# Last attention of a four-layer block: two terms of the reciprocal's correction handed to the value products for three heads in four

## The chip, the cores and the metric

One Trainium2 chip, all 8 cores, each with four of the 32 sequences of 256 tokens and 128 features. The metric is the device time of the slowest core, in microseconds (us). TensorE is PE in the profile, VectorE DVE, ScalarE ACT, GpSimd POOL.

## The reference, cut to what matters

The program runs four layers, each an attention between two feed-forward blocks. Only the last attention (L3) is touched:

```python
qkv = x @ w_qkv + b_qkv                      # 16 heads of 8 features
q = elu(q) + 1; k = elu(k) + 1
attn_num   = einsum('bhid,bhjd->bhij', rope(q), rope(k))
attn_denom = einsum('bhid,bhjd->bhij', q, k)
attn_weights = attn_num / attn_denom         # 256 x 256 for each head, element by element
out = einsum('bhij,bhjd->bhid', attn_weights, v)
return out @ w_out + b_out
```

## The kernel before, in words

`att3` (from L1710) does this attention with a hand-written program for each engine; semaphores (`Signal`) order them. It takes the core's NB = 4 sequences in four turns, one after the other. A turn has 16 heads, taken as 8 pairs (`p` = 0 to 7, `e` = 0, 1); heads are numbered through all turns as n, 64 in all. Keys lie on the partitions in N = 2 halves (`j`), so one head's 256 x 256 weights are a tile of 128 x 512 f32.

The division is a reciprocal by logarithm and exponential with one Newton step. For each head:

- PE writes the denominators into one of four PSUM banks and the numerators into one of two (`products`, L2055 to L2060, the matmul is L2059): 2 + 2 matmuls for a head, with bf16 parts of q and k on 72 rows that are read back from memory by SyncE's DMA queue.
- ACT: `inv` = exp(-ln(den)) (L1994, L1998).
- DVE: `miss` = den * inv (L1828), and `w` = num * inv (L1835).
- The correction w * (2 - miss). For even heads DVE does it in one instruction, (miss - 2) * w (L1838). For odd heads ACT first subtracts two (`correct`, L1984) and POOL multiplies (L1879). Both give the negative weights; the values are stored negated (`values_in`, scalar -1.0).
- PE multiplies by the values (`values`, L2086 to L2097, the matmul is L2095): two f32 matmuls for a head (j = 0, 1) with 32 weight columns each, so a head uses one 32-column group of the array and the two heads of a pair use two different groups. The eight heads' sums go into one bank by groups.

A f32 matmul stands in the trace as two records, so `values` of a pair is 8 records.

The order on PE, written by hand in `turn`: numerators of pair p, values of pair p-2, denominators of pair p+2, then side work by p: outputs of the turn before and the transposes of tokens (p = 2), projection (p = 3, L2042), the rotation's swap of features (p = 6, L2047), projection of values (p = 7, L2053). Numerators wait for both `w` of the pair before; denominators for the pair's banks, that is `miss` two pairs back; values for `w_dve` and `w_pool`.

DVE's order in a pair: two `miss`, two `w`, the correction of the even head, then side work: statistics of the layer norm (p = 0), its application (p = 1, L351), adding the output (p = 2), the rotation's sine product (p = 6, L1797, `turn_swapped`, which waits for PE's swap), the values (p = 0). POOL has its correction and then bias, features, cosine, sum of the rotation, and what is left of the bf16 splits. A `miss` buffer (four of them) is written again only when its correction has been read; a `w` buffer (six) when `values` three pairs back is done.

Of the kernel before, what the change touches and what calls it, by code (L numbers as in the profile page):

```python
# [1710 lines left out]
def att3(nc, g, NB, pre, handed):  # L1711
# [5 lines left out]
    N, GROUPS, MEMBERS, PAIRS, DEN, PARTS = 2, 4, 4, HEADS // 2, 4, 3  # L1717
    ROWS9 = PARTS * PARTS * DK
    VCOL = (MEMBERS + 1) * DK
    with ExitStack() as ctx:  # L1720
# [12 lines left out]
        v = sb(pre + "v", [P, 2, N, HEADS * VCOL])  # L1733
# [3 lines left out]
        two = sb(pre + "two", [P, 1])  # L1737
# [8 lines left out]
        den_ps, num_ps, w_used, w_dve, w_pool, fixed = (Signal(nc, pre + n, PAIRS) for n in ("den_ps", "num_ps", "w_used", "w_dve", "w_pool", "fixed"))  # L1746
# [8 lines left out]
        def head(p, e):  # L1755

            return (2 * p + e) % GROUPS, p // 2

# [30 lines left out]
        with nc.Block() as block:  # L1789
            @block.vector  # L1790
            def _(dve):
# [25 lines left out]
                def turn(t, nxt):  # L1817
                    for p in range(PAIRS):
                        for e in range(2):
                            n = t * HEADS + 2 * p + e  # L1820
                            dve.wait_ge(inverted.sem, inverted.at(t, 2 * p + e + 1))

                            if n >= 4:
                                if e == 0:
                                    dve.wait_ge(w_dve.sem, n // 2 - 1)
                                else:
                                    dve.wait_ge(w_pool.sem, n // 2 - 1)
                            dve.tensor_tensor(miss[:, n % 4, :], den_b[n % DEN][:, :], inv[:, n % 4, :], ALU.mult).then_inc(missed.sem, 1)  # L1828
                        dve.wait_ge(num_ps.sem, num_ps.at(t, p + 1))
                        for e in range(2):  # L1830
                            n = t * HEADS + 2 * p + e

                            if n >= 6 and e == 0:
                                dve.wait_ge(w_used.sem, n // 2 - 2)
                            dve.tensor_tensor(flat(w[:, n % 6]), num_b[e][:, :], inv[:, n % 4, :], ALU.mult).then_inc(roughed.sem, 1)  # L1835
# [21 lines left out]
                dve.memset(two[:, :], -2.0).then_inc(s["cleared"].sem, 1)  # L1857
# [9 lines left out]
                dve.wait_ge(s["cleared"].sem, 2)  # L1867
# [79 lines left out]
            def _(act):  # L1947
# [33 lines left out]
                def correct(n):  # L1981

                    act.wait_ge(missed.sem, n + 1)
                    act.activation(miss[:, n % 4, :], miss[:, n % 4, :], ACT.Identity, bias=two[:, 0:1]).then_inc(fixed.sem, 1)  # L1984

                def turn(t, nxt):
                    for p in range(PAIRS):
# [11 lines left out]
                        if t * PAIRS + p >= 1:  # L1999
                            correct(t * HEADS + 2 * p - 1)  # L2000
# [31 lines left out]
                act.wait_ge(s["cleared"].sem, 2)  # L2032
                each_turn(act, NB, turn)
                correct(NB * HEADS - 1)
# [3 lines left out]
            def _(pe):  # L2038
# [44 lines left out]
                def values(t, p):  # L2083
                    n = t * PAIRS + p
                    pe.wait_ge(w_dve.sem, n + 1)
                    pe.wait_ge(w_pool.sem, n + 1)  # L2086
# [4 lines left out]
                    for j in range(N):  # L2091
                        for e in range(2):
# [3 lines left out]
                                             start=(m == 0 and j == 0), stop=(m == MEMBERS - 1 and j == N - 1))  # L2096
# [55 lines left out]
                pe.wait_ge(s["cleared"].sem, 2)  # L2152
# [390 lines left out]
```

## Time and profile before

| what | value |
|---|---|
| median of 3 runs | 832.86 us (830.14 to 834.37) |
| the profiled execution, its own time | 833.01 us |
| its span on the slowest core (core 3) | 831.1 us |
| spans of the eight cores | 819.4 to 831.1 us |
| granted clock of TensorE, cores | 0.869 to 0.887 |
| PE, DVE, ACT, POOL busy over the span | 81%, 59%, 39%, 25% |

A page of the profile gives busy times by engine and by slice; queries give groups of instructions by line, the order of time, and sums over chosen stretches. Busy time of an engine is the union of its records, so overlapping records count once. The granted clock (PEclk) is a share of 2.4 GHz; a stretch at 0.5 ran at 1.2 GHz.

### The profile page before, as it was taken

Reading aid. Unit: us, or ns where it says so; the run is one execution under the profiler, and the core shown is the slowest. Engines: PE = TensorE matmul, PEld = TensorE weight load, DVE = VectorE, ACT = ScalarE, POOL = GpSimd, SP = SyncE. Lnnn points to the kernel's source line nnn. Section 1 sums busy time; section 2 is a strip of 40 time slices with the busy share of each in tenths; the row PEclk is TensorE's granted clock in tenths of the full one; section 3 lists DMA queues with packets and bytes.
Section 4 is the critical chain, followed back from the end, with each engine's and each line's share of the span. In section 5 each row is a group of like instructions: output and inputs, shape, how many; then the busy total and the mean of one; then the engine's idle time right before and its main releaser. Section 6 shows DMA issues by size and latency. Waiting matters only on the chain. (4 is left out here: it accounts for less than half of the span.)

```text
span 831.1 us, 16313 instructions; the slowest of 8 cores (819.4 to 831.1 us)
## 1 busy us (share of the span) xinstructions
PE 672.6 (81%) x6600; PEld 447.3 (54%) x6600; DVE 487.9 (59%) x1113; ACT 322.6 (39%) x677; POOL 206.3 (25%) x179
## 2 busy tenths in 40 slices
PE   3599999756779898989897988759898358787777
PEld 2377767535647676767675545634565124333334
DVE  5376757457534353434254774446657268989955
ACT  1066656500035353434000322313231459588641
POOL 1223014106101010101000423003240245665430
PEclk9999999955899999999577999869999557689779
DMA  3710000000000000000000000000000232223200
GB/s 105 229 59 3 2 2 3 1 8 32 1 2 3 3 3 2 2 2 3 2 1 0 1 1 0 1 0 1 2 0 1 60 111 87 96 90 103 65 1 25
DMA packets 16234, 23.06 MB, mean 28 GB/s; under 512 B 1776, under 2 KB 12400, under 8 KB 16032
## 3 DMA queue, kind: packets, MB, share of 16 engines
q1 hardware_dynamic: 15104, 21.50, 8.6%
q8 instruction: 52, 0.85, 0.4%
q10 hardware_dynamic: 1056, 0.52, 0.2%
q14 instruction: 22, 0.18, 0.1%
HBM read 18.35 MB, written 3.67 MB: 26 GB/s over the span
## 5 line engine op out<-in xcount | busy, mean ns | idle before, releaser
L2059 PE MATMUL bank<-att_q_rows,att_k_rows 72*128 72x256 bf16 x256 | 48.9, 330 | 33.8 <-DVE att_miss L1828 18.0
L962 POOL TENSOR_TENSOR ffn_hid<-ffn_hid,ffn_share 128x512 f32<-128x512 f32 x32 | 40.7, 1270 | 111.3 <-DVE ffn_hid L922 111.2
L976 ACT ACTIVATE ffn_th<-bank 128x512 f32<-128x512 f32 x36 | 21.6, 599 | 103.7 <-PE bank L1026 103.7
L2059 PEld LDWEIGHTS bank<-att_q_rows,att_k_rows 72*128 72x128 bf16 x256 | 24.5, 112 | 65.8 <-DVE att_miss L1828 22.0
L1531 ACT ACTIVATE att_prob<-bank,att_low 128x256 f32<-128x256 f32 x128 | 50.2, 476 | 23.3 <-DVE att_low L1421 20.4
L1879 POOL TENSOR_TENSOR att_w<-att_miss,att_w 128x512 f32<-128x512 f32 x32 | 45.0, 1407 | 57.2 <-ACT att_miss L1984 34.1
L843 PE MATMUL bank<-wt,ffn_own 128*128 128x128 f32 x256 | 47.5, 352 | 14.0 <-DVE ffn_own L765 14.0
L1421 DVE TENSOR_REDUCE att_low<-bank 128x4 f32<-128x1024 f32 x32 | 39.2, 1224 | 27.7 <-PE bank L1608 27.6
L843 PEld LDWEIGHTS bank<-wt,ffn_own 128*128 128x128 f32 x256 | 42.6, 255 | 21.0 <-DVE ffn_own L765 18.4
L920 DVE SCALAR_TENSOR_TENSOR ffn_hid<-ffn_th,bank 128x512 f32<-128x512 f32 x36 | 24.6, 684 | 43.2 <-ACT ffn_th L976 43.1
L2276 POOL TENSOR_TENSOR att_moved<-att_masked,att_low 128x408 f32<-128x408 f32 x16 | 13.9, 868 | 141.5 <-DVE att_low L2227 141.5
L1007 PEld LDWEIGHTS bank<-wd,ffn_hid 128*128 128x128 f32 x288 | 37.7, 194 | 15.5 <-issue 13.9
L2095 PE MATMUL bank<-att_w,att_v 128*32 128x256 f32 x256 | 43.3, 470 | 2.8 <-POOL att_w L1879 1.5
L1835 DVE TENSOR_TENSOR att_w<-bank,att_inv 128x512 f32<-128x512 f32 x64 | 41.0, 684 | 6.3 <-PE bank L2059 6.3
L417 ACT COPY ffn_xT<-bank 128x512 f32<-128x512 f32 x16 | 9.4, 587 | 87.1 <-PE bank L376 63.2
L1828 DVE TENSOR_TENSOR att_miss<-bank,att_inv 128x512 f32<-128x512 f32 x64 | 41.1, 684 | 3.2 <-ACT att_inv L1998 3.2
L1602 PE MATMUL bank<-att_k,att_q_heads 64*64 64x256 f32 x512 | 41.1, 398 | 1.2 <-issue 1.0
L376 PE MATMUL bank<-const,xn 128*128 128x128 f32 x68 | 17.2, 357 | 28.0 <-DVE xn L351 16.2
L2410 PE MATMUL bank<-mix,prob_spread 128*102 128x128 f32 x256 | 33.1, 285 | 7.5 <-DVE prob_spread L2247 7.5
L1007 PE MATMUL bank<-wd,ffn_hid 128*128 128x128 f32 x288 | 38.6, 279 | 0.6 <-DVE ffn_hid L922 0.3
L1025 PE MATMUL bank<-ffn_xT,wg 128*128 128x512 f32 x64 | 37.5, 669 | 0.0
L1994 ACT ACTIVATE att_inv<-bank 128x512 f32<-128x512 f32 x64 | 34.7, 599 | 6.5 <-PE bank L2059 5.9
(320 smaller groups left out, 1490.5 us busy)
## 6 DMA issues: line engine op xcount, KB each, us to landing
att_q_rows<-parts_dram SPq DMA_DIRECT2D x48, 96.0 KB
att_k_rows<-parts_dram SPq DMA_DIRECT2D x48, 96.0 KB
parts_dram<-att_parts SPq DMA_DIRECT2D x8, 384.0 KB, 3.2
wqkv<-in_L_attn_w_qkv_dram SPq DMA_DIRECT2D x1, 1536.0 KB, 11.3
const<-in_const_dram SPq DMA_DIRECT2D x1, 588.0 KB, 5.1
wd<-in_L_ffn_Wd_dram SPq DMA_DIRECT2D x1, 576.0 KB, 8.7
ffn_raw_int<-in_ffn_w_dram SPq DMA_DIRECT2D x1, 576.0 KB, 4.4
x_all<-in_L_attn_x_dram ACTq DMA_DIRECT2D x2, 256.0 KB, 5.1
```

The costliest lines, as they stand in the source:

```text
L843: last = pe.matmul(acc[:, k * P:(k + 1) * P], own[:, e % OWN, k * P:(k + 1) * P], g["wt"][:, WE1 + e, :], start=(e == 0 and k == 0), stop= ...
L962: pool.tensor_tensor(h, h, share[:, j % 2, :], ALU.mult).then_inc(hid_ready.sem, 1)
L1007: last = pe.matmul(acc[:, k * P:(k + 1) * P], hid[:, j % HID, k * P:(k + 1) * P], g["wd2"][:, j, :], start=(j == 0 and k == 0), stop=(j == ...
L1025: pe.matmul(gb[j % 2][:, :], wg, xT[:, t, :], start=True, stop=True)
L1421: dve.tensor_reduce(low[:, u % 2, :], unit_b[u % 2].rearrange("p half two c -> p (half two) c"), AX.X, ALU.max, negate=True).then_inc(low_ ...
L1531: last = act.activation(prob[:, u % 2, two, half, :], unit_b[u % 2][:, half, two, :], ACT.Exp, bias=low[:, u % 2, 2 * half + two:2 * half ...
L1602: pe.matmul(unit_b[u % 2][cols, half, two, :], q_heads[rows, t % 2, 4 * u + 2 * two + m, :, :].rearrange("p h i -> p (h i)"), k[rows, t % ...
L1828: dve.tensor_tensor(miss[:, n % 4, :], den_b[n % DEN][:, :], inv[:, n % 4, :], ALU.mult).then_inc(missed.sem, 1)
L1835: dve.tensor_tensor(flat(w[:, n % 6]), num_b[e][:, :], inv[:, n % 4, :], ALU.mult).then_inc(roughed.sem, 1)
L1879: pool.tensor_tensor(flat(w[:, n % 6]), miss[:, n % 4, :], flat(w[:, n % 6]), ALU.mult).then_inc(w_pool.sem, 1)
L2059: last = pe.matmul(banks[e][:, j * S:(j + 1) * S], k_rows[:, kind, 2 * p + e, j * P:(j + 1) * P], q_rows[:, kind, 2 * p + e, :], start=Tru ...
L2095: last = pe.matmul(o_b[32 * grp:32 * grp + 32, 0:S], v[:, t % 2, j, at:at + 32], w[:, (2 * n + e) % 6, j, :], start=(m == 0 and j == 0), s ...
```

## The change

Three heads in four (`in_two(n)`: n % 4 != 0) no longer form w * (miss - 2). For them DVE writes `miss` times -0.5 and `w` times -2, each in one scalar_tensor_tensor instruction in place of a tensor_tensor; POOL multiplies the two into a tile of its own, `w_fix` (four places); and PE multiplies the values by `w` and by `w_fix` and sums both in PSUM: -2w + w*miss is the same sum. The other heads (n % 4 = 0) keep DVE's correction. ACT's `correct` and its constant tile go.

Counts: corrections on DVE 32 to 16, on POOL 32 to 48, on ACT 32 to 0; value matmuls 128 to 224 (256 to 448 records). POOL now waits for `w_used` before it writes a place of `w_fix` again; before it waited for ACT's `fixed`.

```diff
-        two = sb(pre + "two", [P, 1])
+        w_fix = sb(pre + "w_fix", [P, 4, N, S])
...
+        def in_two(n):
+            return n % 4 != 0
+        def by_pool(n):
+            return n - (n + 3) // 4
...
                             if n >= 4:
-                                if e == 0:
-                                    dve.wait_ge(w_dve.sem, n // 2 - 1)
+                                if in_two(n):
+                                    dve.wait_ge(w_pool.sem, by_pool(n - 3))
                                 else:
-                                    dve.wait_ge(w_pool.sem, n // 2 - 1)
-                            dve.tensor_tensor(miss[:, n % 4, :], den_b[n % DEN][:, :], inv[:, n % 4, :], ALU.mult).then_inc(missed.sem, 1)
+                                    dve.wait_ge(w_dve.sem, n // 4)
+                            if in_two(n):
+                                dve.scalar_tensor_tensor(out=miss[:, n % 4, :], in0=den_b[n % DEN][:, :], scalar=-0.5, in1=inv[:, n % 4, :],
+                                                         op0=ALU.mult, op1=ALU.mult).then_inc(missed.sem, 1)
+                            else:
+                                dve.tensor_tensor(miss[:, n % 4, :], den_b[n % DEN][:, :], inv[:, n % 4, :], ALU.mult).then_inc(missed.sem, 1)
...
+                            if in_two(n):
+                                dve.scalar_tensor_tensor(out=flat(w[:, n % 6]), in0=num_b[e][:, :], scalar=-2.0, in1=inv[:, n % 4, :],
+                                                         op0=ALU.mult, op1=ALU.mult).then_inc(roughed.sem, 1)
...
-                        dve.wait_ge(roughed.sem, n + 1)
-                        dve.scalar_tensor_tensor(out=flat(w[:, n % 6]), in0=miss[:, n % 4, :], scalar=2.0, in1=flat(w[:, n % 6]),
-                                                 op0=ALU.subtract, op1=ALU.mult).then_inc(w_dve.sem, 1)
+                        if not in_two(n):
+                            dve.wait_ge(roughed.sem, n + 1)
+                            dve.scalar_tensor_tensor(out=flat(w[:, n % 6]), in0=miss[:, n % 4, :], scalar=2.0, in1=flat(w[:, n % 6]),
+                                                     op0=ALU.subtract, op1=ALU.mult).then_inc(w_dve.sem, 1)
...
-                        n = t * HEADS + 2 * p + 1
-                        pool.wait_ge(roughed.sem, n + 1)
-                        pool.wait_ge(fixed.sem, n // 2 + 1)
-                        pool.tensor_tensor(flat(w[:, n % 6]), miss[:, n % 4, :], flat(w[:, n % 6]), ALU.mult).then_inc(w_pool.sem, 1)
+                        for e in range(2):
+                            n = t * HEADS + 2 * p + e
+                            if not in_two(n):
+                                continue
+                            place = by_pool(n)
+                            pool.wait_ge(roughed.sem, n + 1)
+                            if place >= 4:
+                                back = n - 5 if in_two(n - 5) and by_pool(n - 5) == place - 4 else n - 6
+                                pool.wait_ge(w_used.sem, back // 2 + 1)
+                            pool.tensor_tensor(flat(w_fix[:, place % 4]), miss[:, n % 4, :], flat(w[:, n % 6]), ALU.mult).then_inc(w_pool.sem, 1)
...
-                def correct(n):
-                    act.wait_ge(missed.sem, n + 1)
-                    act.activation(miss[:, n % 4, :], miss[:, n % 4, :], ACT.Identity, bias=two[:, 0:1]).then_inc(fixed.sem, 1)
...
-                    pe.wait_ge(w_dve.sem, n + 1)
-                    pe.wait_ge(w_pool.sem, n + 1)
+                    pe.wait_ge(w_dve.sem, n // 2 + 1)
+                    pe.wait_ge(w_pool.sem, by_pool(2 * n + 2))
...
+                            if in_two(2 * n + e):
+                                last = pe.matmul(o_b[32 * grp:32 * grp + 32, 0:S], v[:, t % 2, j, at:at + 32], w_fix[:, by_pool(2 * n + e) % 4, j, :],
+                                                 start=False, stop=(m == MEMBERS - 1 and j == N - 1))
```

The startup wait for DVE's constant goes as well.

## Rows read from the trace of the kernel before

**Rows 1.** The four turns as stretches; columns: us, busy of each engine, PEclk, DMA.

```profile
core 3: us, PE busy (x) PEld busy (x) DVE busy (x) ACT busy (x) POOL busy (x), PEclk, DMA share, GB/s
676.03:708.51 32.48, 25.21 (x132) 11.71 (x132) 29.07 (x53) 25.19 (x49) 20.54 (x16) 0.70 0.33 101
708.51:744.96 36.45, 27.79 (x144) 13.38 (x144) 30.74 (x56) 26.43 (x51) 21.86 (x18) 0.72 0.28 87
744.96:772.41 27.45, 19.64 (x136) 9.78 (x136) 26.23 (x45) 22.59 (x43) 16.91 (x14) 0.94 0.36 110
772.41:802.00 29.59, 21.75 (x127) 10.50 (x128) 26.49 (x54) 17.87 (x33) 13.76 (x10) 0.76 0.09 29
```

**Rows 2.** Groups by line over 660 to 805 us: busy, mean ns, idle before.

```profile
L2059 PE MATMUL bank<-att_q_rows,att_k_rows 72*128 72x256 bf16 x256 | 48.9, 330 | 33.8 <-DVE att_miss L1828 18.0 <-DVE att_w L1835 8.2 <-DMA att_k_rows<-parts_dram 7.0
L1879 POOL TENSOR_TENSOR att_w<-att_miss,att_w 128x512 f32<-128x512 f32 x32 | 45.0, 1407 | 57.2 <-ACT att_miss L1984 34.1 <-DVE att_w L1835 23.2
L2095 PE MATMUL bank<-att_w,att_v 128*32 128x256 f32 x256 | 43.3, 470 | 2.8 <-POOL att_w L1879 1.5 <-ACT att_oT L1979 1.4
L1828 DVE TENSOR_TENSOR att_miss<-bank,att_inv 128x512 f32<-128x512 f32 x64 | 41.1, 684 | 3.2 <-ACT att_inv L1998 3.2
...
L1838 DVE SCALAR_TENSOR_TENSOR att_w<-att_miss,att_w 128x512 f32<-128x512 f32 x32 | 23.8, 743 | 0.0
L1984 ACT ACTIVATE att_miss<-att_miss,att_two 128x512 f32<-128x512 f32 x32 | 23.3, 728 | 9.5 <-DVE att_miss L1828 9.5
```

**Rows 3.** PE in order of time, third turn: start, us, what, [idle before].

```profile
760.59 0.61 PE L2059 MATMUL bank<-att_q_rows,att_k_rows 72*128 72x256 bf16 x4 [0.59 <-DVE att_w L1835]
...
763.59 0.61 PE L2059 MATMUL bank<-att_q_rows,att_k_rows 72*128 72x256 bf16 x4 [0.59 <-DVE att_w L1835]
...
766.11 1.07 PE L2059 MATMUL bank<-att_q_rows,att_k_rows 72*128 72x256 bf16 x8 [0.93 <-DMA att_k_rows<-parts_dram]
767.12 1.06 PE L2095 MATMUL bank<-att_w,att_v 128*32 128x256 f32 x8
...
770.84 1.06 PE L2095 MATMUL bank<-att_w,att_v 128*32 128x256 f32 x8
771.83 1.35 PE L2059 MATMUL bank<-att_q_rows,att_k_rows 72*128 72x256 bf16 x8
```

**Rows 4.** PE in order of time, second turn, pair 6 and the swap.

```profile
733.37 1.03 PE L2059 MATMUL bank<-att_q_rows,att_k_rows 72*128 72x256 bf16 x4 [0.58 <-DVE att_w L1835]
734.34 1.92 PE L2095 MATMUL bank<-att_w,att_v 128*32 128x256 f32 x8
736.19 1.03 PE L2059 MATMUL bank<-att_q_rows,att_k_rows 72*128 72x256 bf16 x4
737.02 1.92 PE L2047 MATMUL bank<-att_feat,const 128*128 128x512 f32 x2
```

**Rows 5.** Two stretches, columns as in rows 1.

```profile
714.00:726.00 12.00, 10.01 (x43) 5.00 (x42) 11.30 (x18) 6.89 (x14) 5.80 (x5) 0.50 0.23 68
...
757.00:773.00 16.00, 11.71 (x89) 5.82 (x88) 16.00 (x27) 15.50 (x31) 10.15 (x9) 1.00 0.41 127
```

**Rows 6.** The page's groups: a scalar_tensor_tensor on DVE that reads PSUM.

```profile
L920 DVE SCALAR_TENSOR_TENSOR ffn_hid<-ffn_th,bank 128x512 f32<-128x512 f32 x36 | 24.6, 684 | 43.2 <-ACT ffn_th L976 43.1
```

**Rows 7.** The page's groups: 32-column matmuls of the second attention (`scores` of att1).

```profile
L2399 PE MATMUL bank<-att_k,q_spread 128*32 128x51 f32 x2048 | 29.4, 210 | 6.3 <-issue 3.5 <-DVE att_masked L2224 2.7
```

**Rows 8.** DVE in order of time, second turn: pairs 1 and 5, and pair 6's rotation.

```profile
714.73 0.69 DVE L1838 SCALAR_TENSOR_TENSOR att_w<-att_miss,att_w 128x512 f32<-128x512 f32 x1
715.33 2.41 DVE L351 TENSOR_SCALAR xn<-x_all,att_mean,att_rstd 128x128 f32<-128x128 f32 x2
...
733.23 0.68 DVE L1838 SCALAR_TENSOR_TENSOR att_w<-att_miss,att_w 128x512 f32<-128x512 f32 x1
...
738.97 0.69 DVE L1797 TENSOR_TENSOR att_rot<-bank,const 128x512 f32<-128x512 f32 x1 [2.06 <-PE bank L2047]
```

**Rows 9.** PE in order of time: the start of the second turn, and the last values.

```profile
713.68 1.04 PE L2059 MATMUL bank<-att_q_rows,att_k_rows 72*128 72x256 bf16 x4 [3.43 <-DVE att_miss L1828]
...
800.83 1.92 PE L2095 MATMUL bank<-att_w,att_v 128*32 128x256 f32 x8 [0.81 <-POOL att_w L1879]
```

More of the change, by code:

```diff
@@ L1745, in att3 @@
         store = g["parts_dram"]
-        den_ps, num_ps, w_used, w_dve, w_pool, fixed = (Signal(nc, pre + n, PAIRS) for n in ("den_ps", "num_ps", "w_used", "w_dve", "w_pool", "fixed"))
+        den_ps, num_ps, w_used, w_dve, w_pool = (Signal(nc, pre + n, PAIRS) for n in ("den_ps", "num_ps", "w_used", "w_dve", "w_pool"))
         logged, inverted, missed, roughed = (Signal(nc, pre + n, HEADS) for n in ("logged", "inverted", "missed", "roughed"))
@@ L1834, in turn @@
                                 dve.wait_ge(w_used.sem, n // 2 - 2)
-                            dve.tensor_tensor(flat(w[:, n % 6]), num_b[e][:, :], inv[:, n % 4, :], ALU.mult).then_inc(roughed.sem, 1)
+                            if in_two(n):
+                                dve.scalar_tensor_tensor(out=flat(w[:, n % 6]), in0=num_b[e][:, :], scalar=-2.0, in1=inv[:, n % 4, :],
+                                                         op0=ALU.mult, op1=ALU.mult).then_inc(roughed.sem, 1)
+                            else:
+                                dve.tensor_tensor(flat(w[:, n % 6]), num_b[e][:, :], inv[:, n % 4, :], ALU.mult).then_inc(roughed.sem, 1)
                         n = t * HEADS + 2 * p
-                        dve.wait_ge(roughed.sem, n + 1)
-                        dve.scalar_tensor_tensor(out=flat(w[:, n % 6]), in0=miss[:, n % 4, :], scalar=2.0, in1=flat(w[:, n % 6]),
-                                                 op0=ALU.subtract, op1=ALU.mult).then_inc(w_dve.sem, 1)
+                        if not in_two(n):
+                            dve.wait_ge(roughed.sem, n + 1)
+                            dve.scalar_tensor_tensor(out=flat(w[:, n % 6]), in0=miss[:, n % 4, :], scalar=2.0, in1=flat(w[:, n % 6]),
+                                                     op0=ALU.subtract, op1=ALU.mult).then_inc(w_dve.sem, 1)
                         if p == 2 and t >= 1:
@@ L1855, in turn @@
                             values_in(t)
-                dve.memset(two[:, :], -2.0).then_inc(s["cleared"].sem, 1)
                 features(dve, 0)
@@ L1866, in _ @@
                 turn_swapped(1)
-                dve.wait_ge(s["cleared"].sem, 2)
+                dve.wait_ge(s["cleared"].sem, 1)
                 values_in(0)
@@ L2095, in values @@
                             last = pe.matmul(o_b[32 * grp:32 * grp + 32, 0:S], v[:, t % 2, j, at:at + 32], w[:, (2 * n + e) % 6, j, :],
-                                             start=(m == 0 and j == 0), stop=(m == MEMBERS - 1 and j == N - 1))
+                                             start=(m == 0 and j == 0), stop=(m == MEMBERS - 1 and j == N - 1 and not in_two(2 * n + e)))
+                            if in_two(2 * n + e):
+                                last = pe.matmul(o_b[32 * grp:32 * grp + 32, 0:S], v[:, t % 2, j, at:at + 32], w_fix[:, by_pool(2 * n + e) % 4, j, :],
+                                                 start=False, stop=(m == MEMBERS - 1 and j == N - 1))
                     last.then_inc(w_used.sem, 1)
@@ L2151, in _ @@
                 denominators(0, 1)
-                pe.wait_ge(s["cleared"].sem, 2)
                 project_values(0)
```

4 lines of the change are left out of this document (removed).

## The prediction

> **What bounds the kernel now.** I read the stretches of the four turns first, then the groups by line, then the order of time on PE and on DVE. In the stretches [rows 1] DVE is busy 112.5 of 126.0 us, PE 94.4 (20 to 28 in a turn), ACT 92.1, POOL 73.1: this attention hangs on DVE, with 13.5 us in which it waits. PE has 31.6 us of idle time, but at a granted clock of only 0.70 to 0.76 in three of the four turns. The groups [rows 2] say what DVE does: 64 `miss`, 64 `w` of the same kind, 32 corrections of 743 ns. PE's idle time before L2059 ends mostly on DVE's `miss` and `w`, POOL's before L1879 on ACT's subtraction; L2095 waits for almost nothing.
>
> The order of time in the third turn [rows 3] shows the undisturbed rhythm: numerators at 760.59 and 763.59, so 3.0 us a pair, which is DVE's five instructions at 0.6 us from start to start; PE idles 0.59 us before each numerators. How fast could PE go alone? Where it waited for nothing, eight products took 766.11 to 767.12 = 1.01 us, and one `values` 770.84 to 771.83 = 0.99: 2.00 us a pair. At the low clock [rows 4] it is 0.97 + 1.85 + 0.83 = 3.65. Both clocks last for long [rows 5]: 0.50 (1.2 GHz) from 714 to 726 us, 1.00 (2.4 GHz) from 757 to 773. The clock fell around PE's wait of 3.43 us at the start of the second turn [rows 9].
>
> **The change part by part.**
>
> DVE: 16 corrections go, in odd pairs (even pairs hold n % 4 = 0). At 0.6 us from start to start that is 9.6 us; at their mean of 743 ns [rows 2], 11.9. The new `miss` and `w` are scalar_tensor_tensor with an operand in PSUM instead of tensor_tensor: 684 ns [rows 6] against 684 [rows 2], so nothing. DVE then needs 3.0 us in even pairs, 2.4 in odd ones, 2.7 on average.
>
> ACT: 32 subtractions go, 23.3 us [rows 2]. ACT was 92 of 126 us busy, and nothing but POOL waited for them; covered by DVE's rhythm, worth 0 to -1.4. I take 0.
>
> POOL: 48 products for 32. At 1.3 us each (45.0 / 32 = 1.41 is the mean with DVE's correction beside it [rows 2]) 16 more are 20 to 23 us, 73 becomes about 95 of 126. In an odd pair POOL has two in a row, 2.6 to 2.8 us in a rhythm of 2.9, with its side work on top in some pairs. The chain from `w` to POOL loses ACT's step and its wait, and `values` comes a whole pair later, which hides 2.6 us. Queued behind a late product on POOL are the splits and the rotation's sum; who waits for them are ACT's casts. 0 in the likeliest case.
>
> PE: 96 more matmuls, 192 records. The length of `values` is set by the fuller column group. Before, each head's group had four records; now a corrected-in-two head has eight, and every pair has at least one such head. What is the price of a record? Going from the full to the half clock lengthened `values` by 1.85 - 0.99 = 0.86 us [rows 3, 4], which is therefore its clock-bound part at 2.4 GHz: four records of a group, 0.215 each. Four more add 0.86 us a pair at the full clock, 1.71 at the half: 2.86 and 5.36 us a pair, or 27.5 and 55 us over 32 pairs. The bounds: nothing below 0.86, as the records of one group can't overlap; above, in strict order, see the third rival.
>
> So at the full clock PE (2.86) becomes the slower of the two by a little, and at the half clock (5.36) it is far the slower. The 9.6 us of DVE can't be collected where PE is next. Step by step, against this execution's 833.0:
>
> - (a) undisturbed pairs, a dozen of them at 3.0: to 2.86, -0.13 each, -1.6.
> - (b) the norm's application in pair 1, three times, 2.41 us on DVE [rows 8]: DVE is last, the correction is gone, -0.6 each, -1.8.
> - (c) the rotation's sine product waits 2.06 us for the swap; from numerators to it 733.37 to 738.97 = 5.6 us at the half clock [rows 4, 8], in two turns. At the full clock 5.6 shrinks to 2.0 (pair work, with its `values`) + 1.1 (half of the swap's 1.9 and a tail) + 0.86 = 4.0: -1.6 each, -3.2. At the half clock +1.7 each.
> - (d) pairs 2 to 5 of the second turn, 714.73 to 733.23 = 18.5 us [rows 8], mostly at the half clock: with the full clock back earlier, -1.1.
> - (e) pairs with side work on PE (projections, outputs, tokens: four records of 0.1 to 0.2 us each) have PE at 3.3 to 3.7; where DVE had covered it, +0.3 in five or so, +1.6.
> - (f) first turn's start at the half clock, `values` of pairs 0 and 1: +1.1.
> - (g) the end: nothing hides the last `values` (POOL is waited for 0.81 us [rows 9]); +0.86 for it, and heads 62 and 63 are both POOL's now, some +0.8 more; +1.7 (3 at the half clock).
>
> Sum: -1.6 - 1.8 - 3.2 - 1.1 + 1.6 + 1.1 + 1.7 = -3.3, or **830** us. The profiled execution, 833.01, stands 0.15 above the median of the runs, so the same number serves for both. With every term at its other end for this case (ACT's -1.4, (a) to (d) a third larger, (e) to (g) halved) it is -9, with PE's gaps less well filled +1, badly filled +5.
>
> **The rivals.**
>
> *The low clock stays (slower).* At a mean clock of 0.70, 0.72, 0.94 and 0.76 [rows 1], some 45% of the time before ran at 1.2 GHz. From 714 to 733 us PE was 83% busy [rows 5], so about 3 us of 18.5 were free, and four `values` bring 6.8 more: +3.7 to +6.8 in these pairs; the fourth turn's first pairs are alike but fewer, +3; the swaps +3.4; start and end +4; less (a) and (b). All of it would be +12; as PE would idle less, and the full clock stood where PE kept an even rhythm [rows 5], I count half, +6: 839. It decides from the point where a pair at the half clock takes PE 5.4 us and DVE 3.0. For it: the clock stayed low for 12 us at 83% busy. Against: PE's wait at a turn's start, 3.43 us, shrinks by the 0.86 to 1.7 us of the values before it.
>
> *DVE's relief goes through (faster).* If the fall of the clock at the turns' starts is gone altogether, DVE's 9.6 us and PE's time at the low clock are both given back: -8 to -11, 823. For it: the third turn, at 0.94, took 27.5 us against 32.5 and 36.4 of the others [rows 1]. Against: 2.86 a pair on PE.
>
> *The matmuls keep strict order.* In program order a head's four records (two of `w`, two of `w_fix`) stand together, then those of the other group. If a record couldn't start before the one ahead of it in the program had started, three in four would run alone: an odd pair would need 13 steps of 0.215 and an even one 9, for 5 if that order ruled today as well, +1.7 and +0.86, on average 3.3 us a pair on PE: +0.43 over the 2.86 for each of 32 pairs, +14 on the 830, 844. The second attention speaks against it [rows 7]: there too four records in a row go to one group before the next group's turn comes, and 2048 records took 29.4 us, 14 ns each, while 51 columns at 0.215 us for 256 are 43 ns. Three ran at once, and strict order would allow 1.3. The Trainium skill has this rule, in "TensorE: Matmul & The Clock Gate", section "The mechanism": matmuls start and end in program order, without reordering, though tiles overlap. By that rule the rival's time would hold; the row of the second attention does not bear it out [rows 7].
>
> *POOL is late.* In pair 7 it has two products, cosine and rotation sum, some 5.5 us in a rhythm of 3.3. If the lateness reaches the next pair's `miss` or `values`, 1 to 3 us a turn for three turns, 833 to 839. Before, POOL was 60% busy [rows 1], now 75%.
>
> *The change doesn't do what it says:* PE's added records hide, with no effect on its length. The records of a group can't be hidden behind each other, so I give it no more than 0.02, near 829.
>
> **How the numbers follow.** What a measurement here can tell from no change is 0.5%, 4.2 us. Likeliest case, mixed clock with PE next: 0.50, from 824 to 838, of which 0.20 lies below 828.7 and 0.05 above 837. DVE's relief through: 0.17. Low clock: 0.21, of which 0.18 is slower by over 0.5%. POOL late: 0.06, of which 0.02 slower. Strict order: 0.04. No effect on PE: 0.02. Faster 0.20 + 0.17 = 0.37; slower 0.18 + 0.05 + 0.02 + 0.04 = 0.29; the same 0.34. The range runs from 822 (the relief case without its last us) to 841 (the low clock a little above its price); strict order, the lowest end and the full low-clock sum are left out.
>
> **What the profile after would show.** 448 value records, no ACT line for the subtraction, 48 products on POOL. Undisturbed, `values` to the next products takes 1.85 us at 2.4 GHz (2.8 and 1.9 in turn would mean strict order), and the numerators come 2.9 us apart with no wait before them, in place of 0.59. The odd pairs on DVE show a gap of some 0.5 us that ends on PE. Granted clock of the turns above 0.75 speaks for the sum, below 0.70 for the first rival. DVE busy falls from 112.5 to about 102. POOL's name at the end of DVE's or PE's waits in pairs 0 and 1 would show the fourth rival. The forecast is wrong if the third turn gets longer, or if pair 1 does not lose its 0.6 us.

## The result, and the profile after

The changed kernel takes 820.64 us (median of 4 runs, 820.03 to 821.88) where the kernel before took 831.89 (median of 4): a ratio of 0.9875, 95% interval 0.9849 to 0.9900, so 1.25% faster (the medians are 11 us apart, a quotient of 0.9865, inside the interval). The prediction was 830 with a range of 822 to 841: the result lies below the range, nearest to the rival "DVE's relief goes through" (823), which had a chance of 0.17. Some executions of every kernel are several per cent longer at a lower granted clock on one die; all ratios here leave them out, the medians of the table below do not.

The profiled execution took 820.06 us. Its slowest core is core 0 (818.1 us); I read core 3, the one read before, which fell from 831.1 to 817.0. First its stretches: the whole of this attention (first `miss` to the end of the last output product), then its second and third turn from `miss` to `miss`.

```profile
core 3: us, PE busy (x) PEld busy (x) DVE busy (x) ACT busy (x) POOL busy (x), PEclk, DMA share, GB/s
664.89:791.14 126.25, 105.26 (x744) 56.73 (x744) 106.38 (x190) 77.19 (x152) 91.31 (x72) 0.92 0.29 89
698.84:731.36 32.52, 28.03 (x195) 15.07 (x193) 29.08 (x52) 21.54 (x44) 26.16 (x22) 0.95 0.31 98
731.36:758.33 26.97, 23.34 (x179) 12.64 (x177) 23.66 (x41) 17.85 (x35) 23.13 (x19) 1.00 0.39 114
```

The same three stretches of the kernel before, cut at the same landmarks:

```profile
669.37:804.50 135.13, 98.23 (x552) 47.34 (x552) 115.01 (x206) 96.47 (x185) 73.07 (x56) 0.75 0.27 83
706.12:742.56 36.44, 27.78 (x147) 13.37 (x144) 30.73 (x55) 26.42 (x53) 21.85 (x18) 0.72 0.27 85
742.56:770.01 27.45, 19.37 (x135) 9.48 (x132) 26.23 (x44) 22.68 (x45) 18.07 (x15) 0.94 0.37 112
```

Two columns tell most of it. The attention is 8.9 us shorter, and the granted clock rose from 0.75 to 0.92. The gain sits where the clock had been low: 3.9 us in the second turn (0.72 to 0.95), 0.5 in the third (0.94 to 1.00), and 2.8 and 1.7 in the first and the fourth. DVE lost 8.6 us of work (9.6 to 11.9 were counted) and POOL gained 18.2 (20 to 23).

The groups by line on core 3, which answer to [rows 2]:

```profile
L1904 POOL TENSOR_TENSOR att_w_fix<-att_miss,att_w 128x512 f32<-128x512 f32 x48 | 65.6, 1382 | 31.3 <-DVE att_w L1850 31.3
L2111 PE MATMUL bank<-att_w,att_v 128*32 128x256 f32 x256 | 46.1, 401 | 2.1 <-POOL att_w_fix L1904 1.3 <-ACT att_oT L2004 0.8
L2075 PE MATMUL bank<-att_q_rows,att_k_rows 72*128 72x256 bf16 x256 | 40.2, 292 | 19.3 <-DVE att_miss L1839 9.2 <-DMA att_k_rows<-parts_dram 5.7 <-DVE att_w L1850 4.3
L2114 PE MATMUL bank<-att_w_fix,att_v 128*32 128x256 f32 x192 | 39.9, 387 | 0.0
...
L1839 DVE SCALAR_TENSOR_TENSOR att_miss<-bank,att_inv 128x512 f32<-128x512 f32 x48 | 31.3, 680 | 5.2 <-ACT att_inv L2018 5.2
...
L1857 DVE SCALAR_TENSOR_TENSOR att_w<-att_miss,att_w 128x512 f32<-128x512 f32 x16 | 13.5, 842 | 0.0
```

The products' records, untouched by the change, took 330 ns on average before and 292 now, as more of them ran at 2.4 GHz. The new form of `miss` takes 680 ns, as the old. PE waits 19.3 us before the products where it waited 33.8. POOL's product no longer waits for ACT.

PE in order of time in the third turn, at the full clock, answering to [rows 3] (L2111 is `w`, L2114 `w_fix`, L2075 the products):

```profile
752.77 1.05 PE L2075 MATMUL bank<-att_q_rows,att_k_rows 72*128 72x256 bf16 x8
753.75 0.83 PE L2111 MATMUL bank<-att_w,att_v 128*32 128x256 f32 x5
...
755.60 1.05 PE L2075 MATMUL bank<-att_q_rows,att_k_rows 72*128 72x256 bf16 x8
756.58 0.63 PE L2111 MATMUL bank<-att_w,att_v 128*32 128x256 f32 x4
757.03 0.61 PE L2114 MATMUL bank<-att_w_fix,att_v 128*32 128x256 f32 x4
757.47 0.62 PE L2111 MATMUL bank<-att_w,att_v 128*32 128x256 f32 x4
757.90 0.62 PE L2114 MATMUL bank<-att_w_fix,att_v 128*32 128x256 f32 x4
758.46 0.61 PE L2075 MATMUL bank<-att_q_rows,att_k_rows 72*128 72x256 bf16 x4
```

`values` takes 753.75 to 755.60 = 1.85 us in an even pair and 756.58 to 758.46 = 1.88 in an odd one, and a pair takes 2.83 with no wait before the products. The price of the added records (0.86 us a pair, 2.86 in all) was right, and strict order (1.9 and 2.8 in turn) is excluded. The rows of the odd pair show it directly: in the program the first head's two `w` records are followed by its two of `w_fix`, but the four `w` records of both heads start before the first of `w_fix`.

PE where the second turn begins, answering to [rows 9]:

```profile
707.17 0.61 PE L2075 MATMUL bank<-att_q_rows,att_k_rows 72*128 72x256 bf16 x4 [2.80 <-DVE att_miss L1839]
...
709.26 1.49 PE L2111 MATMUL bank<-att_w,att_v 128*32 128x256 f32 x5
...
712.39 0.61 PE L2075 MATMUL bank<-att_q_rows,att_k_rows 72*128 72x256 bf16 x4
...
714.77 0.63 PE L2111 MATMUL bank<-att_w,att_v 128*32 128x256 f32 x4
```

The wait is still 2.80 us (3.43 before) and the clock still falls: at 709.26 the records run at 1.2 GHz. But at 712.39 four products take 0.61 us, which is 2.4 GHz again, and so it stays at 714.77. Before, the stretch from 714 to 726 us was at 0.50 throughout [rows 5]. The clock's fall wasn't avoided; its return came much sooner.

### The profile page after: what moved, and what is told of

Same layout as the page of the kernel before. It is cut to its first block and busy times, and to the rows that moved or that the text cites. A ratio compares the mean times of both kernels' runs of the same rounds, so it can differ in the third digit from the quotient of the medians.

```text
span 818.1 us, 16674 instructions; the slowest of 8 cores (810.9 to 818.1 us)
## 1 busy us (share of the span) xinstructions
PE 675.4 (83%) x6792; PEld 453.2 (55%) x6792; DVE 478.2 (58%) x1096; ACT 303.5 (37%) x645; POOL 224.7 (27%) x195
## 5 line engine op out<-in xcount | busy, mean ns | idle before, releaser
L1904 POOL TENSOR_TENSOR att_w_fix<-att_miss,att_w 128x512 f32<-128x512 f32 x48 | 65.6, 1382 | 33.3 <-DVE att_w L1850 33.3
L843 PE MATMUL bank<-wt,ffn_own 128*128 128x128 f32 x256 | 45.5, 343 | 13.7 <-DVE ffn_own L765 13.7
L2075 PE MATMUL bank<-att_q_rows,att_k_rows 72*128 72x256 bf16 x256 | 41.1, 296 | 18.8 <-DVE att_miss L1839 9.2
L1421 DVE TENSOR_REDUCE att_low<-bank 128x4 f32<-128x1024 f32 x32 | 39.2, 1224 | 28.8 <-PE bank L1608 28.7
L843 PEld LDWEIGHTS bank<-wt,ffn_own 128*128 128x128 f32 x256 | 41.2, 248 | 19.5 <-DVE ffn_own L765 18.2
L2111 PE MATMUL bank<-att_w,att_v 128*32 128x256 f32 x256 | 47.4, 409 | 2.1 <-POOL att_w_fix L1904 1.3
L2075 PEld LDWEIGHTS bank<-att_q_rows,att_k_rows 72*128 72x128 bf16 x256 | 22.9, 103 | 41.7 <-DVE att_miss L1839 12.8
L2114 PE MATMUL bank<-att_w_fix,att_v 128*32 128x256 f32 x192 | 40.4, 390 | 0.0
L2428 PE MATMUL bank<-mix,prob_spread 128*102 128x128 f32 x256 | 32.8, 283 | 7.7 <-DVE prob_spread L2265 7.7
L2018 ACT ACTIVATE att_inv<-att_inv 128x512 f32<-128x512 f32 x64 | 37.0, 637 | 0.0
```

Of the source, the lines that this page charges most:

```text
L843: last = pe.matmul(acc[:, k * P:(k + 1) * P], own[:, e % OWN, k * P:(k + 1) * P], g["wt"][:, WE1 + e, :], start=(e == 0 and k == 0), stop= ...
L1421: dve.tensor_reduce(low[:, u % 2, :], unit_b[u % 2].rearrange("p half two c -> p (half two) c"), AX.X, ALU.max, negate=True).then_inc(low_ ...
L1904: pool.tensor_tensor(flat(w_fix[:, place % 4]), miss[:, n % 4, :], flat(w[:, n % 6]), ALU.mult).then_inc(w_pool.sem, 1)
L2018: act.activation(inv[:, n % 4, :], inv[:, n % 4, :], ACT.Exp, scale=-1.0).then_inc(inverted.sem, 1)
L2075: last = pe.matmul(banks[e][:, j * S:(j + 1) * S], k_rows[:, kind, 2 * p + e, j * P:(j + 1) * P], q_rows[:, kind, 2 * p + e, :], start=Tru ...
L2111: last = pe.matmul(o_b[32 * grp:32 * grp + 32, 0:S], v[:, t % 2, j, at:at + 32], w[:, (2 * n + e) % 6, j, :], start=(m == 0 and j == 0), s ...
```

## The experiments

Their times as ratios to the kernel before, and what their traces show of this attention. "Attention" is the time from the first `miss` to the end of the last output product, "rest" from there to the end of the core's span; both, and the clock, are medians over the eight cores of the one profiled execution of each kernel. DVE "busy" means that its removed instructions were put back on a tile that nobody reads; the filler and the warm start are matmuls whose result changes nothing.

| kernel | median us | ratio (95%) | attention | clock | rest |
|---|---|---|---|---|---|
| before | 831.89 | 1 | 136.1 | 0.74 | 26.4 |
| changed | 820.64 | 0.9875 (0.9849 to 0.9900) | 126.5 | 0.92 | 24.0 |
| before + PE's load | 825.43 | 0.9920 (0.9899 to 0.9942) | 130.6 | 0.91 | 23.9 |
| changed - added matmuls | 831.49 | 0.9983 (0.9963 to 1.0003) | 135.9 | 0.71 | 26.1 |
| changed + ACT busy | 819.77 | 0.9861 (0.9837 to 0.9886) | 126.8 | 0.91 | 25.6 |
| changed + DVE busy, from SBUF | 832.00 | 1.0002 (0.9985 to 1.0020) | 137.7 | 0.90 | 25.4 |
| changed + DVE busy, from PSUM | 825.05 | 0.9923 (0.9909 to 0.9938) | 131.9 | 0.91 | 24.9 |
| changed, both `w` first | 819.49 | 0.9849 (0.9829 to 0.9869) | 126.3 | 0.91 | 24.0 |
| before + filler | 831.41 | 0.9993 (0.9971 to 1.0015) | 137.5 | 0.77 | 26.4 |
| changed + filler | 820.07 | 0.9867 (0.9839 to 0.9895) | 126.5 | 0.92 | 24.0 |
| before + parallel columns | 830.02 | 0.9991 (0.9969 to 1.0012) | 135.9 | 0.74 | 24.7 |
| two heads in four | 822.45 | 0.9881 (0.9856 to 0.9906) | 127.5 | 0.92 | 25.4 |
| four heads in four | 827.78 | 0.9950 (0.9927 to 0.9973) | 132.1 | 0.90 | 25.4 |
| both `w` first + warm start | 820.03 | 0.9858 (0.9828 to 0.9887) | 126.0 | 0.94 | 24.0 |
| changed + wait for ACT | 823.18 | 0.9890 (0.9855 to 0.9924) | 129.9 | 0.90 | 24.0 |
| two in four + wait for ACT | 824.09 | 0.9901 (0.9868 to 0.9934) | 130.3 | 0.91 | 24.0 |
| two in four - added matmuls | 827.90 | 0.9955 (0.9931 to 0.9979) | 132.2 | 0.77 | 25.4 |

**1. PE's load alone.** In the kernel before, three heads in four:

```diff
+                            if twice:
+                                last = pe.matmul(o_b[...], v[...], w[:, (2 * n + e) % 6, j, :], start=False, ...)
```

> The kernel before with only PE's load of the change: for three heads in four each value matmul runs twice (the second adds the same product again, so those heads count double in the output). Nothing is taken from DVE or ACT. Theory A, the added matmuls pay for themselves by holding TensorE's clock up: granted clock of this attention rises from about 0.75 to 0.85 or more, and the time is 0 to 5 us below the kernel before (ratio 0.994 to 1.000). Theory B, the clock is a by-product and DVE's relief is the gain: the time is 2 to 8 us above the kernel before (ratio 1.002 to 1.010), whatever the clock shows.

Measured: 0.9920, 6.5 us faster, with nothing taken from any engine and 192 records more on PE. On core 3, whole attention, second and third turn:

```profile
665.66:795.64 129.98, 108.93 (x744) 57.49 (x744) 115.84 (x206) 96.70 (x185) 72.27 (x56) 0.91 0.29 86
700.82:734.30 33.48, 28.27 (x196) 14.87 (x194) 31.04 (x55) 26.42 (x52) 21.68 (x18) 0.95 0.31 96
734.30:761.76 27.46, 23.58 (x179) 12.51 (x176) 26.23 (x45) 22.93 (x45) 17.77 (x15) 1.00 0.34 107
```

DVE and ACT are as busy as before (115.8 and 96.7 against 115.0 and 96.5 us), the clock is at 0.91, and the attention is 5.2 us shorter. Theory A holds, and even beyond its range: the added matmuls more than pay for themselves. In the third turn of this core, where the clock had been at 0.94 already, the same load changes nothing (27.45 and 27.46 us): the gain goes with the clock, and is not one of the longer `values` as such. What follows the attention gains too, 26.4 to 23.9 us. There seven of the eight cores had run 25.8 to 26.6 us at a granted clock of 0.82 or 0.83; now seven run 23.9 to 24.0 at 0.93 or more.

**2. The change without its matmuls.**

```diff
-                            if in_two(2 * n + e):
-                                last = pe.matmul(o_b[...], v[...], w_fix[...], start=False, ...)
```

> The changed kernel without its 96 added value matmuls (w_fix is made by POOL and waited for, but not multiplied, so the output lacks that term). DVE's and ACT's relief stay. Theory A (clock): the granted clock of this attention falls back from 0.90 to 0.80 or less and the turns with the layer norm lose what they had gained; the time is 825 to 831 us (ratio to before 0.992 to 0.999). Theory B (DVE's relief): less work on PE and the same relief, so at least as fast as the changed kernel, 812 to 820 us (ratio 0.976 to 0.986).

Measured: 0.9983, the interval includes 1. Core 3, attention and third turn:

```profile
661.26:797.31 136.05, 103.51 (x552) 49.83 (x552) 106.60 (x190) 76.78 (x152) 91.14 (x72) 0.70 0.27 83
...
732.54:761.98 29.44, 26.13 (x129) 11.73 (x128) 23.79 (x40) 17.65 (x35) 23.02 (x19) 0.61 0.34 104
```

DVE has 106.6 us of work, as in the changed kernel, and the attention takes as long as before. So all the other parts of the change together, DVE's and ACT's relief and POOL without its wait, bring nothing without the added matmuls. The third turn is 2 us longer than before at a clock of 0.61: PE was busy 26.1 of 29.4 us there, most of it at 1.2 GHz, with only 3 us left in which it waited. That is theory A's outcome. Why the clock stayed down here and not in the third turn before isn't shown.

**3, 4, 5. ACT's and DVE's loads put back**, each into the changed kernel on a tile that nobody reads:

```diff
+                    act.wait_ge(missed.sem, n + 1)
+                    act.activation(spare[...], flat(xT[:, 0:2, :]), ACT.Identity, bias=...)
...
+                        else:
+                            dve.scalar_tensor_tensor(out=spare[...], in0=flat(xT[:, 0:2, :]), scalar=2.0, in1=flat(xT[:, 0:2, :]), ...)
...
+                            if e == 1 and n % 4 == 3:
+                                dve.scalar_tensor_tensor(out=spare[...], in0=num_b[e][:, :], scalar=-2.0, in1=inv[:, n % 4, :], ...)
```

> The changed kernel with ACT's 32 instructions put back at their old places, waiting for the same miss, but writing a tile that nobody reads. If ACT's relief was worth nothing, as predicted: within 1 us of the changed kernel (ratio to before 0.987 to 0.989). If ACT's place in the chain from the projection through Ln and Exp to miss was part of the gain: 3 to 6 us above it (ratio 0.991 to 0.995).

> The changed kernel with DVE's 16 corrections of the odd pairs put back as instructions of the same form on a tile that nobody reads. Theory B (DVE's relief is the gain): 8 to 11 us above the changed kernel, that is back at the kernel before (ratio 0.997 to 1.001). Theory A (PE is next at 2.86 us a pair and the gain is the clock's): 2 to 5 us above it (ratio 0.990 to 0.994).

> The changed kernel with one more DVE instruction in each odd pair, as in the run with DVE's corrections put back, but of the form of w: one operand from PSUM, written to a tile that nobody reads. The first such run had its 16 instructions at 1410 ns, beside POOL's products. If it was their two SBUF operands that collided with POOL: 680 ns each now, POOL's products back at a median of 1.28 us, and the time 3 to 6 us above the changed kernel (ratio to before 0.991 to 0.995). If 0.6 us of DVE in each odd pair cost the whole gain: again at the kernel before (0.998 to 1.002).

ACT's load costs nothing, 0.9861. DVE's, put back in the first way, costs the whole gain (1.0002), which is theory B's number. I don't take it for that, because of these rows (core 3):

```profile
L1861 DVE SCALAR_TENSOR_TENSOR att_spare<-att_xT 128x512 f32<-128x512 f32 x16 | 22.4, 1401 | 0.0
...
720.14 2.95 POOL L1908 TENSOR_TENSOR att_w_fix<-att_miss,att_w 128x512 f32<-128x512 f32 x2
720.57 1.39 DVE L1861 SCALAR_TENSOR_TENSOR att_spare<-att_xT 128x512 f32<-128x512 f32 x1
```

The 16 instructions took 1401 ns each where the removed ones had 743 [rows 2]: they start while POOL has its two products of an odd pair. The second form costs 678 ns, and the time is 825.05, 0.5% above the changed kernel, or 5.4 us in the attention. Unlike the correction, which stood behind both `w`, this instruction stands ahead of one for which PE waits, so I take its price for an upper limit. Neither run measures what DVE's relief is worth; runs 10 and 14 come nearer.

**6. Another order of the added matmuls** (both heads' `w`, then both heads' `w_fix`):

> The changed kernel with another order of the same value matmuls: both heads' w, then both heads' w_fix, so that at most two records in a row go to one column group instead of four. If the groups run independently of program order (values to the next products already take 1.85 us, four times 0.215 more than before): no change, ratio to before 0.986 to 0.989. If program order costs something that the trace hides: 2 to 6 us faster than the changed kernel.

Measured: 0.9849, its interval overlaps that of the changed kernel, and the attention is 126.3 us against 126.5. Program order costs nothing.

**7, 8. Filler while PE waits for DVE.** After the numerators of pair 1, in the second and fourth turn (ten matmuls in the kernel before, eight in the changed one):

```diff
+                            for _ in range(5):
+                                for grp in (2, 3):
+                                    pe.matmul(o_b[32 * grp:32 * grp + 32, 0:S], <32 zero columns of v>, xT[:, 0, :], start=False, stop=False)
```

> The kernel before plus ten f32 matmuls at pair 1 of the second and of the fourth turn, on weight columns that are all zero, added to the open sums (the result stays the reference's). They stand between the numerators and the values of the pair, so they fill PE's idle time while DVE does the norm's statistics, 2.2 us at the full clock, and lie on no other path. Theory A (the clock is the gain of PE's added load): the second turn, 36 us at a granted clock of about 0.74, gets 2 to 3.5 us shorter with a clock above 0.85, the fourth 0 to 1; the time is 2 to 5 us below the kernel before (ratio 0.994 to 0.998). Theory C (the order on PE, not the clock, made e1 faster): no change or 1 to 2 us slower (1.000 to 1.002).

> The same filler, eight matmuls each time, in the changed kernel. Theory A: its second turn holds 0.90 to 0.95 already, so little is left: within 1.5 us of the changed kernel (ratio to before 0.985 to 0.989), gaining only on cores whose second turn was at 0.90. Theory C: 1 to 3 us slower than the changed kernel, since it sits on a busier PE.

Measured 0.9993 and 0.9867: the first expectation failed, the second held for theory A. PE of the kernel before with filler, core 3:

```profile
702.90 2.35 PE L2116 MATMUL bank<-att_xT,att_v 128*32 128x256 f32 x20
705.09 1.03 PE L2095 MATMUL bank<-att_w,att_v 128*32 128x256 f32 x8
707.39 0.61 PE L2059 MATMUL bank<-att_q_rows,att_k_rows 72*128 72x256 bf16 x4 [1.28 <-DVE att_miss L1828]
...
712.80 1.01 PE L2059 MATMUL bank<-att_q_rows,att_k_rows 72*128 72x256 bf16 x4 [2.61 <-DVE att_miss L1828]
```

With the filler the first wait is 1.28 us (3.43 without) and the clock held across it; it fell in the next pair, at a wait of 2.61 us (the products at 712.80 run at 1.2 GHz). One patch moved the fall by a pair and no more. "No change" is also what theory C (the order on PE, not the clock) expected of this run, so it doesn't decide against C. The third turn of run 1 speaks against it, where the load met a clock that was high already and brought no gain.

**9. As many records, side by side.** Zero columns on the two column groups that the pair doesn't use:

```diff
+                            other = (grp + 2) % GROUPS
+                            if 1 <= p <= PAIRS - 2:
+                                pe.matmul(o_b[32 * other:32 * other + 32, 0:S], <32 zero columns of v>, w[:, (2 * n + e) % 6, j, :], start=False, stop=False)
```

> The kernel before plus matmuls on all-zero weight columns in the two column groups that the pair doesn't use (pairs 1 to 6 of each turn, 96 of them, half of the changed kernel's extra in each group), beside the pair's own. They add no length: four groups run where two did. The result stays the reference's. If what holds the clock is how much of the array works: clock above 0.85 and 3 to 8 us faster than before (ratio 0.990 to 0.996). If it is for how long PE is busy at all: clock at 0.75 as before and the same time (0.998 to 1.002).

```profile
659.90:795.93 136.03, 98.31 (x744) 48.32 (x744) 115.08 (x206) 96.47 (x185) 72.79 (x56) 0.75 0.26 83
```

744 records as in run 1, but PE busy for 98.3 us as before, clock 0.75 as before, ratio 0.9991. With as many records laid end to end (run 1, whose weights were the values and not zero), it rose. Run 9 and run 1 differ in both, so which of the two counts stays open.

**10, 11. Two and four heads in four.**

```diff
-            return n % 4 != 0
+            return n % 2 == 1
```

> The change for two heads in four, the odd ones: DVE keeps its 32 corrections, ACT's subtraction goes, POOL has its 32 products, PE 64 added matmuls. Each pair still has one column group with eight records, so values are as long as in the changed kernel, 0.86 us longer than before. If PE's load holds the clock and DVE's relief is worth 5 us on top (as the runs so far say), this one gets the first and not the second: 824 to 827 us (ratio to before 0.990 to 0.994), granted clock of the attention about 0.9. If the number of matmuls counts and not the length: the clock stays between, 0.80 to 0.85, and the time at 827 to 831.

> The change for all heads: no correction on DVE, 64 products on POOL (two in each pair, 2.6 us, and its side work, some 115 us of 126), 128 added matmuls on PE with the same length of values. Theory POOL-bound: DVE's and PE's waits now end on POOL in pairs with side work, 2 to 8 us above the changed kernel (ratio to before 0.990 to 0.998). Rival: PE, at 2.85 us a pair, is the bound in both, and the time stays within 1.5 us of the changed kernel (0.985 to 0.989).

Two in four came out at 0.9881, below what I expected from adding the parts (0.990 to 0.994): DVE keeps all 32 corrections there (113.4 us busy on core 3), and the attention takes 127.5 us, 1.0 more than with three in four. So DVE's relief, with the 16 more products that it costs POOL, is worth about 1 us, and something else that this kernel shares with the changed one is worth some 3: either ACT's subtraction or POOL's wait for it. Four in four, 0.9950, is 6 us slower than the changed kernel by the ratios. Who waited for whom there, core 3:

```profile
POOL att_w_fix L1904 <- DVE att_w L1850: 11.6, 5, 7.1
POOL att_w_fix L1904 <- PE bank L2113: 11.2, 11, 1.9
```

POOL has 104.5 us of work in 131 and waits 11.2 us for PE to release places of `w_fix`; with its two products in every pair the third turn gets 1.7 us longer than in the changed kernel (27.0 to 28.7), the fourth 2.2 (32.8 to 35.0).

**12. A warm start.** Nine full-width matmuls in PE's idle time before the first turn and in its pair 1, with run 6's order.

> The changed kernel in the order of the run with both w first, plus nine f32 matmuls of 128 columns whose result is overwritten: six before the first turn, where PE waits for the rows from memory, and three in its pair 1, where it waits for DVE. Their place is idle time. If the low clock of the first turn (0.77) is what makes it 34 us, that turn gets 0.5 to 2 us shorter (ratio to before 0.982 to 0.986). If the idle time is not where the clock falls: no change (0.984 to 0.988); if they are on the path: 1 to 3 us slower.

Measured: the first turn gets shorter, 34.1 to 32.9 us (medians of the eight cores), but the second gets 0.8 longer, and the ratio, 0.9858, can't be told from 0.9849 or 0.9875. No version here is shown to be faster than the changed kernel.

**13, 14, 15. The wait for ACT.** ACT's instructions as in run 3, and POOL's wait for them ahead of each odd head's product:

```diff
+                            if e == 1:
+                                pool.wait_ge(fixed.sem, n // 2 + 1)
```

> The changed kernel with ACT's 32 instructions put back (on a tile that nobody reads) and POOL again waiting for them before the product of each odd head. If the wait for ACT was part of the gain: 2 to 4 us above the changed kernel (ratio to before 0.989 to 0.993), and POOL's idle time ends on ACT. If it is covered by the pair that lies between a product and its values: within 1.5 us of the changed kernel (0.984 to 0.988).

> The two-in-four kernel with the same: ACT's instructions and POOL's wait for them. It then has the loads and the waits of the kernel before with PE's load (0.992). If the wait for ACT makes the difference between that run and the two-in-four kernel (0.988): 0.991 to 0.993. If not, and something else in that run was slower: 0.987 to 0.989.

> The two-in-four kernel without its added value matmuls (the odd heads' second term is left out of the output): the kernel before without ACT's subtraction and without POOL's wait for it, DVE and PE loaded as before. If that wait only counts once PE's load holds the clock: no change against before, 0.997 to 1.001, clock of the attention about 0.75. If it counts by itself: 0.993 to 0.996.

By the times alone the first two are unclear: 0.9890 and 0.9901, at the lower edge and just below what was expected of the wait, with intervals that reach the kernels without it. The attention's own time is sharper, as the start of the attention, which differs by some us from run to run, is left out: 126.5 to 129.9 and 127.5 to 130.3. With ACT's load and no wait (run 3) it was 126.8, and no core of run 3 (126.3 to 128.6) reaches one of run 13 (129.0 to 132.6), nor one of run 10 (126.9 to 128.1) one of run 14 (129.6 to 132.1). So it is the wait, 3 us, and not ACT's work, by one profiled execution of each kernel. Waits and the third turn on core 3 of the changed kernel with the wait put back:

```profile
POOL att_w_fix L1907 <- ACT att_spare L2012: 3.8, 3, 3.4
...
PE bank L2122 <- POOL att_w_fix L1907: 3.7, 2, 2.7
...
727.57:756.45 28.88, 24.33 (x175) 13.11 (x176) 23.72 (x40) 22.51 (x43) 22.94 (x20) 0.94 0.34 105
```

PE waits 3.7 us for POOL's product before `values`, 1.3 in the changed kernel. The third turn, where the clock is high in both, is 28.9 us against 27.0. Run 15 shows that it counts without PE's load too: 0.9955, attention 132.2, where the kernel before has 136.1. There ACT's work is gone with the wait, and no run at the low clock tells them apart.

All together, the attention in us:

| | PE's load as before | with PE's load |
|---|---|---|
| DVE as before, POOL waits for ACT | 136.1 | 130.6 (and 130.3) |
| DVE as before, no wait | 132.2 | 127.5 |
| DVE relieved (POOL has 16 products more), POOL waits for ACT | not run | 129.9 |
| DVE relieved, no wait | 135.9 | 126.5 |

PE's load is worth 5.5, 4.7 and 9.4; the wait 2.8 to 3.9; DVE's relief 0.4 to 1.0 with PE's load, and without it -3.7, at a clock of 0.71 against 0.77. What makes this last loss isn't shown.

## Why the prediction was wrong, point by point

- **What bounds the kernel: half right.** DVE was busiest, but what there was to gain lay in its 13.5 us of waiting and in the low clock, not in its 16 corrections.
- **Counts and prices held**: 0.86 us a pair on PE (1.85 against 0.99), 2.83 us a pair (2.86 said), `miss` at 680 ns in its new form (684 said), POOL's work 73 to 91 us (95 said), DVE's 112.5 to about 105 (102 said).
- **The step that failed is the choice of the likeliest case**, "mixed clock with PE next". I let the clock return "earlier" in term (d) and gave -1.1, and weighed the added length of `values` as a cost in (e), (f) and (g), +4.4. PE's load by itself turned out at -5.5 us in the attention and -2.5 in the stage behind it, which I had not looked at (the kernel as a whole gained 6.5). I used the one row on the low stretch, PE busy 10.01 of 12.00 us at 0.50 [rows 5], for the slow rival alone ("the clock stayed low for 12 us at 83% busy"). It shows just as well an engine with few gaps left at the low clock. What more work in those gaps would do was open, and could go down as well as up; I gave it only the way up. Term (d), pairs 2 to 5 of the second turn, came out at -2.1 us on core 3 (16.17 to 14.04) where -1.1 stood; term (g), from the last pair's first `miss` to the end, at -0.25 (8.00 to 7.75) where +1.7 stood. Term (e) was not measured by itself.
- **ACT at 0: the load right, the wait wrong.** I wrote that `values` comes a pair later and hides 2.6 us, though POOL's 34.1 us of waiting for ACT stood in [rows 2]. The wait cost 3 us; of these, PE's own wait for POOL's product shows 2.4 (1.3 to 3.7 us on core 3).
- **DVE's terms (a) and (b), -3.4: over-sized.** Measured 0.4 to 1.0, POOL's added work included. Pair 1 did lose time, as (b) said: 5.31 to 4.45 us from its first `miss` to the next pair's in the second turn (medians of the eight cores). But pair 0 ahead of it went from 6.22 to 7.00 and gave that back. The correction that DVE keeps in pair 0 took 0.69 us before and 1.46 now, where it started with 0.91 us of an instruction of POOL still to go:

```profile
708.51 0.69 DVE L1838 SCALAR_TENSOR_TENSOR att_w<-att_miss,att_w 128x512 f32<-128x512 f32 x1
...
701.23 1.46 DVE L1857 SCALAR_TENSOR_TENSOR att_w<-att_miss,att_w 128x512 f32<-128x512 f32 x1
```

  With PE's load alone (run 1) both pairs are as before, 6.22 and 5.31. The price of the corrections that stay, 842 ns on average where it had been 743, was missing in the prediction. In (a) PE takes 2.83 us a pair, as said, but the gap of 0.5 us on DVE in every odd pair didn't come: on core 3 DVE waits for PE's products four times in all, 6.2 us, 4.1 of them at the start.
- **(c), the swap: right in kind.** It was counted at the full clock, and the turns with the swap ran at it: DVE's wait for it in the second turn is 0.73 us on core 3, where it was 2.06, and with PE's load alone 0.36.
- **The rival with the right time had the wrong mechanism in part.** "The fall of the clock is gone altogether": it still falls, after a wait of 2.80 us, and returns within 6 us. Its name, DVE's relief, was wrong: without the added matmuls the relief does nothing (run 2), and with them it is worth 0.4 to 1.0 us. That its time, 823, came near was luck.
- **Strict order: refuted** by `values` at 1.85 and 1.88 us and by run 6. The Trainium skill, in "TensorE: Matmul & The Clock Gate", section "The mechanism", has matmuls in program order in start and end; the trace does not agree: the records of two column groups start interleaved, as if each group had its own order.
- **POOL late: not at three in four, but at four in four** (run 11), 5.6 us in the attention.
- **The clock's sign was read right, its price wrong.** A granted clock above 0.75 was to speak for the sum; it came to 0.92, and the sum was 9 us too high. Of the cases only the one with a chance of 0.17 went down to 822, where the range ended.

## What to carry to other kernels

Where PE has spare time and the trace shows it at 1.2 GHz for long stretches, price work added to it from both sides: here 192 more records made the kernel 0.8% faster, and 16 instructions less on the busiest engine, with ACT's relief too but without the added matmuls, made it no faster. Test a gain by adding the load without the relief and the relief without the load, before it is put down to the relief. An instruction put back for a test must stand in the same place, with operands of the same kind and the same neighbours: one that was meant to cost 0.6 us cost 1.4, and one ahead of a wait instead of behind it cost 5 us in all for a relief worth 1. An instruction that stays can get dearer when its neighbours move: price those too.

## What the runs showed of the hardware

- In a turn with PE busy 26.1 of 29.4 us the granted clock was 0.61 on average, so for more than three quarters of it at 1.2 GHz (run 2). In the changed kernel it fell after a wait of 2.80 us and was back by 712.4 us, and PE had no idle time between. Adding 192 records side by side on idle column groups, with zero weights, left it at 0.75; laid end to end, with the values as weights, they took it to 0.91. Whether the length or the weights made the difference wasn't told apart.
- A DVE instruction on 128 x 512 f32 with both operands in SBUF took 1401 ns on average when it started during a product of POOL, 678 with one operand in PSUM, and POOL's products had a mean of 1509 ns beside the first and 1382 in the changed kernel. By the Trainium skill, "GPSIMD Engine Reference", section "Specifications", POOL shares its SBUF interfaces with VectorE and collides with instructions that have two SBUF inputs; the two durations agree with that. In the changed kernel the corrections that start with 0.37 or 0.91 us of an instruction of POOL still to go take 0.91 to 0.93 and 1.46 us, the undisturbed ones 0.68: most of what is left of the other is added.
- Four records in a row on one column group don't hold up the other group: the 16 records of an odd pair take 1.88 us, where eight, four on each group, took 0.99.
